# Four gated layers on one core: weights prepared in all eight steps of a layer with the scale applied in the split, input sums on VectorE, low parts on GpSimd

### What does this kernel compute?

```python
def _conv_ref(coeffs, W, b, threshold):
    gate = jax.nn.sigmoid(jnp.einsum('bcnd,ed->bcne', coeffs, W) + b)
    gated = coeffs * gate
    return jnp.where(jnp.abs(gated) < threshold, jnp.float32(0.0), gated)

def _gn(v, G=32, eps=1e-5):
    B_, H_, W_, C_ = v.shape
    g = v.reshape(B_, H_, W_, G, C_ // G)
    m = jnp.mean(g, axis=(1, 2, 4), keepdims=True)
    s = jnp.var(g, axis=(1, 2, 4), keepdims=True)
    return ((g - m) / jnp.sqrt(s + eps)).reshape(v.shape)

for i in range(4):
    x = x + _conv_ref(_gn(x), W[i], b[i], threshold[i])
```

### Which lines change?

The preparation of a quarter of the next layer's weight takes two steps in place of one and so runs through all eight steps of a layer, by new slot tables. Both halves of a quarter share one scale; GpSimd no longer multiplies the pieces by it in place, but ScalarE takes it as the scale of the copy that writes the high part, and VectorE as the scalar of a `scalar_tensor_tensor` that writes the low part. The sums T1 to T4 move from GpSimd to VectorE, and all low parts of the input go to GpSimd. Semaphores for stored weights are kept by part, and the reload follows a slot table. The sums for the scale are spread in the bank of another phase.

```diff
-LOW_ON_POOL = {(A11_B11, 1), (A12_B21, 1), (S2_T2, 0), (S2_T2, 1), (S1_T1, 0), (S3_T3, 0), (S3_T3, 1), (S4_B22, 1),
-               (A22_T4, 0), (A22_T4, 1)}
-
 T1, T2, T3, T4 = range(4)
-T_SLOT = {(T1, 0): -7, (T1, 1): -6, (T2, 0): -2, (T2, 1): 0, (T3, 0): 4, (T3, 1): 5, (T4, 0): 6, (T4, 1): 9}
-
-PREP_STEP = 1
-HIGH_WEIGHT_SLOT = [4, 6, 9, 11]
-LOW_WEIGHT_SLOT = [5, 6, 9, 11]
-COMBINE_SLOT = [4, 6, 8, 10]
+T_SLOT = {(T1, 0): -7, (T1, 1): -6, (T2, 0): -2, (T2, 1): 0, (T3, 0): 4, (T3, 1): 5, (T4, 0): 6, (T4, 1): 8}
+
+
+PREP_STEPS = 2
+SUM_WEIGHT_SLOT = [3, 4]
+SCALE_WEIGHT_SLOT = 6
+COMBINE_SLOT = [8, 11, SLOTS + 1, SLOTS + 4]
+HIGH_WEIGHT_SLOT = [7, SLOTS, SLOTS + 3, SLOTS + 7]
+LOW_WEIGHT_SLOT = [8, SLOTS + 1, SLOTS + 5, SLOTS + 8]
+STORE_WEIGHT_SLOT = [9, SLOTS + 2, SLOTS + 6, SLOTS + 9]
+LOAD_WEIGHT_SLOT = -5
+FIRST_LOAD_WEIGHT_SLOT = 1
+
+RELOAD_SLOT = [2, 4, 9, 8, 10, 12, 14]
...
-            engine.wait_ge(lo_pool if (phase, pair) in LOW_ON_POOL else lo_dve, low_count(step, phase, pair))
+            engine.wait_ge(lo_ready, split_pair(step, phase, pair))
...
+        def preps_of(slot, table):
+
+            found = []
+            for i, at in enumerate(table):
+                step, r = divmod(slot - at, SLOTS)
+                layer, t = divmod(step, layer_steps)
+                if r == 0 and 0 <= layer < LAYERS - 1 and t % PREP_STEPS == 0:
+                    found.append((layer + 1, t // PREP_STEPS, i))
+            return found
...
-                prep = prep_of(step)
-                if prep:
-                    for part, at in enumerate(LOW_WEIGHT_SLOT):
-                        if r == at + 1:
-                            store_split(*prep, part)
-                prep = prep_of(step + 1)
-                if prep and r == LOW_WEIGHT_SLOT[-1] + 1:
-                    sp.wait_ge(w_lo_ready, 4 * prep_index(*prep))
-                    load_piece(*prep, 0)
-                    load_piece(*prep, 1)
-                if r % 2 == 0 and r > 0 or r == 0:
-                    done, phase = (step, r // 2 - 1) if r > 0 else (step - 1, PHASES - 1)
-                    if 0 <= done < steps - 1 and done % layer_steps == layer_steps - 1:
+                for prep in preps_of(slot, STORE_WEIGHT_SLOT):
+                    store_split(*prep)
+                if slot == FIRST_LOAD_WEIGHT_SLOT:
+                    load_pieces(1, 0)
+                for layer, e, _ in preps_of(slot, [LOAD_WEIGHT_SLOT]):
+                    if (layer, e) != (1, 0):
+                        load_pieces(layer, e)
+                for phase, at in enumerate(RELOAD_SLOT):
+                    done, first = divmod(slot - at, SLOTS)
+                    if first == 0 and 0 <= done < steps - 1 and done % layer_steps == layer_steps - 1:
...
-                if part == 0:
-                    act.wait_ge(scaled_pieces, 2 * n + 2)
-                else:
+                act.wait_ge(w_scaled, n + 1)
...
-                nc.scalar.activation(to, src, ACT.Copy).then_inc(w_hi_ready, 1)
+                nc.scalar.activation(to, src, ACT.Copy, scale=w_scale[:, n % QUARTER:n % QUARTER + 1])\
+                    .then_inc(w_hi_ready, 1)
...
-                if prep and r == 0:
-                    sum_piece(*prep, 0)
-                    sum_piece(*prep, 1)
-                if prep:
-                    for part, at in enumerate(HIGH_WEIGHT_SLOT):
-                        if r == at:
-                            high_weights(*prep, part)
+                for prep in preps_of(slot, SUM_WEIGHT_SLOT):
+                    sum_piece(*prep)
+                for prep in preps_of(slot, HIGH_WEIGHT_SLOT):
+                    high_weights(*prep)
...
-            def low_part(step, phase, pair):
-                dve.wait_ge(hi_ready, split_pair(step, phase, pair))
-                q, rows = (PHASES * step + phase) % N_RING, slice(2 * pair, 2 * pair + 2)
-                nc.vector.tensor_tensor(n_lo[:, q, rows, :], low_source(step, phase, pair), n_hi[:, q, rows, :],
-                                        ALU.subtract).then_inc(lo_dve, 1)
...
+                top, inv, scale = w_max[:, r:r + 1], w_inv[:, r:r + 1], w_scale[:, q:q + 1]
+                nc.vector.tensor_reduce(top, spread_bank(layer, e)[:, 0:2 * P], AXIS.X, ALU.max)\
+                    .then_inc(w_max_ready, 1)
...
+            def wait_normed(step, quarter, pair):
+                dve.wait_ge(normed_act, norm_count(step, quarter, pair))
+
+            def t1(step, b):
+                wait_normed(step, B11, b)
+                wait_normed(step, B12, b)
+                if step > 0:
+                    wait_low(dve, step - 1, S3_T3, b)
+                nc.vector.tensor_tensor(t_a[:, 2 * b:2 * b + 2, :], normed(B12, step, b), normed(B11, step, b),
+                                        ALU.subtract).then_inc(t_ready[T1], 1)
+
+            def t2(step, b):
+                wait_normed(step, B22, b)
+                if step > 0:
+                    wait_low(dve, step - 1, A22_T4, b)
+                dve.wait_ge(t_ready[T1], t_count(step, b))
+                nc.vector.tensor_tensor(t_b[:, 2 * b:2 * b + 2, :], normed(B22, step, b), t_a[:, 2 * b:2 * b + 2, :],
+                                        ALU.subtract).then_inc(t_ready[T2], 1)
+
+            def t3(step, b):
+                wait_low(dve, step, S1_T1, b)
+                nc.vector.tensor_tensor(t_a[:, 2 * b:2 * b + 2, :], normed(B22, step, b), normed(B12, step, b),
+                                        ALU.subtract).then_inc(t_ready[T3], 1)
+
+            def t4(step, b):
+                wait_normed(step, B21, b)
+                wait_low(dve, step, S2_T2, b)
+                rows = t_b[:, 2 * b:2 * b + 2, :]
+                nc.vector.tensor_tensor(rows, normed(B21, step, b), rows, ALU.subtract).then_inc(t_ready[T4], 1)
...
-                nc.vector.tensor_tensor(lo, src, hi, ALU.subtract).then_inc(w_lo_ready, 1)
+                nc.vector.scalar_tensor_tensor(out=lo, in0=src, scalar=w_scale[:, n % QUARTER:n % QUARTER + 1], in1=hi,
+                                               op0=ALU.mult, op1=ALU.subtract).then_inc(w_lo_ready, 1)
...
-            low_part(0, A11_B11, 0)
             scale_weights(0, 2)
             scale_weights(0, 3)
             for e in range(QUARTER):
                 low_weights(0, e, 0)
...
-                if prep and r == 2:
-                    scale_weights(*prep)
-                for split in splits_of(slot, LOW_SLOT):
-                    if split[1:] not in LOW_ON_POOL:
-                        low_part(*split)
+                for layer, e, _ in preps_of(slot, [SCALE_WEIGHT_SLOT]):
+                    scale_weights(layer, e)
+                for at, (t, b) in in_slot(slot, T_SLOT, 0):
+                    if t == T1:
+                        t1(at, b)
+                    if t == T2:
+                        t2(at, b)
+                    if t == T3:
+                        t3(at, b)
+                    if t == T4:
+                        t4(at, b)
...
-                if prep:
-                    for part, at in enumerate(LOW_WEIGHT_SLOT):
-                        if r == at:
-                            low_weights(*prep, part)
+                for prep in preps_of(slot, LOW_WEIGHT_SLOT):
+                    low_weights(*prep)
...
-            def scale_piece(layer, e, h):
-                n = prep_index(layer, e)
-                pool.wait_ge(w_scaled, n + 1)
-                ap = flat(landing(layer, e, h))
-                nc.gpsimd.tensor_scalar(ap, ap, w_scale[:, n % QUARTER, h:h + 1], 1.0, ALU.mult, ALU.mult)\
-                    .then_inc(scaled_pieces, 1)
...
-                    pool.wait_ge(scaled_pieces, 2 * n + 2)
+                    pool.wait_ge(w_summed, 2 * n + 2)
...
-                scale_piece(0, e, 0)
-                scale_piece(0, e, 1)
-                if e == 1:
-                    low_part(0, A11_B11, 1)
+            low_part(0, A11_B11, 0)
+            low_part(0, A11_B11, 1)
+            coefficients(2)
+            coefficients(3)
+            low_part(0, A12_B21, 0)
...
-                    if split[1:] in LOW_ON_POOL:
-                        low_part(*split)
-                for at, (t, b) in in_slot(slot, T_SLOT, 0):
-                    if t == T1:
-                        t1(at, b)
-                    if t == T2:
-                        t2(at, b)
-                    if t == T3:
-                        t3(at, b)
-                    if t == T4:
-                        t4(at, b)
+                    low_part(*split)
                 post = post_of(slot - 1)
                 if post:
                     add(*post)
                 for at, b in placed(slot, AGGREGATE_SLOT):
                     coefficients(BATCHES * at + b)
-                if prep and r == 2:
-                    scale_piece(*prep, 0)
-                    scale_piece(*prep, 1)
-                if prep:
-                    for order, at in enumerate(COMBINE_SLOT):
```

(135 more changed lines are left out.)

1 line of the change is left out of this document (removed).

### What did one profiled run look like?

The page is one execution under the profiler, slowest core; times in us unless marked ns, Lnnn a source line. Parts: engine busy times, 40 slices in busy tenths (PEclk is TensorE's granted clock), DMA queues, the critical chain, the costliest instruction groups (busy, mean ns, idle before and its releaser), DMA issues. The chain is left out here.

```text
span 2566.4 us, 32764 instructions
## 1 busy us (share of the span) xinstructions
PE 2367.4 (92%) x10816; PEld 1060.5 (41%) x10816; DVE 2045.3 (80%) x2660; ACT 1991.7 (78%) x3458; POOL 1937.0 (75%) x1446
## 2 busy tenths in 40 slices
PE   4498898999999889999999998899999999999997
PEld 2143343344444334344444443344444444444443
DVE  5688898887778888887877898888787877777864
ACT  5887777788778777788888777778878887779873
POOL 4977877787777678777777877887777777777773
PEclk9699999999999999999999999999999999999998
DMA  4367577766877666877687777568778766677645
GB/s 148 97 167 183 155 211 184 180 181 154 246 221 203 187 169 165 211 171 193 170 243 193 195 194 203 156 179 206 175 196 253 184 161 158 175 195 193 163 113 131
DMA packets 244202, 465.64 MB, mean 181 GB/s; under 512 B 16448, under 2 KB 37952, under 8 KB 244032
## 3 DMA queue, kind: packets, MB, share of 16 engines
q1 hardware_dynamic: 174400, 329.32, 37.7%
q0 software_dynamic: 69632, 134.23, 31.4%
HBM read 307.25 MB, written 156.24 MB: 181 GB/s over the span
## 5 line engine op out<-in xcount | busy, mean ns | idle before, releaser
L450 PE MATMUL banks<-n_hi,w_hi 128*128 128x512 f16 x3584 | 1368.2, 382 | 132.5 <-POOL n_lo L875 81.4
L450 PE MATMUL banks<-n_lo,w_hi 128*128 128x512 f16 x3584 | 1366.8, 381 | 0.0
L450 PE MATMUL banks<-n_hi,w_lo 128*128 128x512 f16 x3584 | 1366.7, 381 | 0.0
L539 ACT ACTIVATE n<-xs,coef 128x128 f32<-128x128 f32 x2048 | 848.9, 497 | 12.7 <-DVE coef L724 12.7
L450 PEld LDWEIGHTS banks<-n_hi,w_hi 128*128 128x128 f16 x3584 | 352.2, 98 | 586.5 <-POOL n_lo L875 112.4
L521 ACT ACTIVATE banks<-banks,bias,z_scale 128x512 f32<-128x512 f32 x512 | 361.5, 742 | 277.7 <-DVE banks L649 273.8
L450 PEld LDWEIGHTS banks<-n_hi,w_lo 128*128 128x128 f16 x3584 | 352.6, 98 | 428.8 <-issue 10.4
L450 PEld LDWEIGHTS banks<-n_lo,w_hi 128*128 128x128 f16 x3584 | 352.5, 98 | 417.9 <-issue 9.1
L869 POOL DMA_DIRECT2D gated<-out_t x192 | 237.8, 1239 | 251.6 <-DVE gated L695 249.5
L695 DVE SCALAR_TENSOR_TENSOR gated<-banks,threshold,gated 128x1024 f32<-128x1024 f32 x256 | 328.4, 1283 | 92.2 <-ACT banks L529 88.9
L529 ACT ACTIVATE banks<-gated 128x1024 f32<-128x1024 f32 x256 | 260.9, 1019 | 152.1 <-DVE gated L688 152.1
(11 more groups left out here) (75 smaller groups left out, 1847.4 us busy)
## 6 DMA issues: line engine op xcount, KB each, us to landing
out_t<-gated SPq DMA_DIRECT2D x256, 512.0 KB, 5.8
xs<-out_t SPq DMA_DIRECT2D x192, 512.0 KB, 5.6
gated<-out_t POOLq DMA_DIRECT2D x192, 512.0 KB, 7.1
xs<-x_t SPq DMA_DIRECT2D x64, 512.0 KB, 5.3
gated<-x_t POOLq DMA_DIRECT2D x64, 512.0 KB, 7.3
landed<-w_t SPq DMA_DIRECT2D x26, 512.0 KB, 5.7
w_split<-split_hi SPq DMA_DIRECT2D x84, 128.0 KB, 5.2
w_split<-split_lo SPq DMA_DIRECT2D x84, 128.0 KB, 2.2
```

The lines of the kernel that those rows point to most:

```text
L450: last = nc.tensor.matmul(banks[:, bank(step, phase, e // 2).start + e % 2, :], w[:, phase, e, k * P:(k + 1) * P], n[:, quarter, k, :], st ...
L539: last = nc.scalar.activation(of_sample(to, s), of_sample(src, s), ACT.Identity, scale=coef[:, b % 2, 0, col:col + 1], bias=coef[:, b % 2, ...
```

### How long did it take before?

| | before |
|---|---|
| median of 3 runs | 2568.3 us (2563.14 to 2573.93) |
| profiled execution, its own time | 2567.93 us |
| its span | 2566.4 us |
| mean granted TensorE clock | 0.982 of full |
| TensorE busy | 2367.4 us (92%) |
| VectorE busy | 2045.3 us (80%) |
| ScalarE busy | 1991.7 us (78%) |
| GpSimd busy | 1937.0 us (75%) |
| DMA | 181 GB/s over the span |

### Did it help?

Run time went down by 3.8%.

| | before | after |
|---|---|---|
| median | 2568.56 us | 2470.66 us |
| ratio, 95% interval | | 0.9618 [0.9597, 0.9638] |
| span of the profiled execution | 2566.4 us | 2469.3 us |
| mean granted TensorE clock | 0.982 | 0.988 |
| busy: TensorE / VectorE | 2367.4 / 2045.3 us | 2345.4 / 2157.9 us |

The kernel became 3.8% faster. The first fence is the windows view of the kernel after, for a stretch of the second layer and one of the last layer. They answer to the earlier trace rows.

A forecast was written before the change was run, and what follows sets the result against it. TensorE was taken to set the pace at 72.4 us a step without preparation, preparing steps being slowed by late VectorE and GpSimd lists. 2568 - 97 (preparing steps) - 6 (start) = 2465 us, range 2420 to 2560.

The forecast's parts named there:

- The loss in preparing steps: Twelve preparing steps of the first three layers lose 12.2 us each on TensorE, some 145 us; 97 come back.
- The 2 us lost in each of 24 steps: After the change, VectorE's tight list, also waiting for GpSimd, still costs some 2 us per step, 48 us.
- GpSimd's relief: Eight sums leave GpSimd per step and four low parts come: about 11 us less, so low parts should be on time.
- VectorE, narrow but fitting,: VectorE, with eight sums and half a preparation, stands at 65 to 70 us in a step of 72.4.
- The start: TensorE's 37.4 us gap at the kernel's start gets 6 us shorter without scaling on GpSimd.
- The other side: VectorE contends with GpSimd, needs over 80 us in each of 32 steps, about 2600 us; slower given chance 0.13.

### Why was the prediction right?

**The main cause** is that the preparation of a quarter of a weight takes two steps in place of one. With that part of the change alone the kernel took 2473.3 us, against 2470.7 for the whole change and 2568 before. The forecast of 2465 us was 6 us low, the size of a term for the start that did not come. The run with the spreading alone still had the new reload of the weights and one scale for both halves of a quarter. The reload is not the gain: the last step of a layer and the first of the next took 146.6, 146.7 and 145.1 us together before and 148.6, 148.4 and 148.2 in that run. One scale shortens an instruction of VectorE by about 1.9 us in each preparation, 23 us of its time in all; no run shows what that alone is worth.

Why a step with a whole quarter's preparation is long is shown in part. In the kernel before, the low parts of the weights stand still beside GpSimd. With copies in their place that read one input, and the subtraction left out, the kernel took 2528.1 us against 2565.3, so 37 us hang on that. In the kernel before, ScalarE also waits, once in each of the twelve preparations, until the part before has been stored from the one split buffer (us in all, times, longest):

```profile
ACT split_hi L595 <- DMA w_split<-split_hi: 47.0, 12, 4.7
```

With the spreading alone this wait is gone, and so is VectorE's wait of 82 us in all for the high parts and the stores. No run takes these waits out by themselves, so their share of the gain stays open.

**The loss in preparing steps** was read as 12.2 us in each of twelve steps, 145 us, because TensorE started fewer matmuls there; of it the forecast left 48 us, 2 us in each of 24 steps. Step by step in the timeline, 626 us for eight steps, against 580 at the 72.5 us of the last layer, make 139 us in three layers; 594 us after leave 42. So 97 us came back where 97 were forecast. That the two agree so closely is luck: the twelve preparing steps lost 149 us, and the step behind each four of them took only about 68 us, which the forecast did not count. The 2 us lost in each of 24 steps, an estimate without a row behind it, measured 1.7. The granted clock in a preparing stretch rose from 0.97 to 1.00.

**GpSimd's relief** was a step of the argument that the runs did not bear out: the forecast took GpSimd, 11 us lighter in each step, as the reason that low parts would come on time. GpSimd did become lighter, 1574 in place of 1937 us, but with the sums left on GpSimd, the preparation spread and the scale in the split the kernel took 2456.3 us, and with the sums moved, the preparation spread and GpSimd's scaling kept it took 2440.3. By their ratios to the kernel before, the whole change is 12 and 28 us slower than these two. Its two smaller parts help where the preparation is crowded into one step (2508.9 us without spreading, against 2565 before on the same chip), and each helps a little on top of the spreading (by the same ratios the scale in the split about 15 us, the moved sums about 31), but together they gain nothing over spreading alone.

**VectorE, narrow but fitting,** was right: 65 to 70 us of work were forecast for a step of 72.4, and 213 us busy for 1066 matmuls make 67 us for the 336 of a step. The eight sums took 1.53 us in the mean, costed at 1.61. What was left unsaid is that much of this is standing still: with the weights' low parts made by an instruction that reads one input and leaves out the subtraction, 1.2 us in place of 4.0, the changed kernel took 2433.8 us.

**The start** was to be 6 us shorter without scaling on GpSimd. It was not. The last combination of the first layer's weights on GpSimd ended at 89.1 us, against 89.4 before: there ScalarE's high part, VectorE's low part and GpSimd's combination wait for each other in turn, and scaling was no part of that chain. TensorE's gap shrank by 2 us, from 37.4 to 35.2, and with GpSimd's scaling kept and the rest changed it was 34.0. A wait of 5.8 us for a low part came new.

**The other side** named contention between VectorE and GpSimd, at over 80 us a step. The contention is there, as the 4.0 us show, but at 67 us it left room.

**Why the two smaller parts do not add up** was seen in the timelines. In nine of the twelve preparations of the changed kernel GpSimd's low part starts 0.06 us before the sum T4 on VectorE, and T4 and the first low part of the weight take 3.1 us each. With GpSimd's scaling passes back T4 comes first, and both take 1.2 us. The nine steps in which this order changes fall from 679 to 643 us together, and the steps behind them stay (667 and 665). That is more than the 28 us, and the first steps of the layers lose 7 us of it again. No run changes the order alone, so that it is the cause is read from the traces and not isolated. With the sums back on GpSimd, and its scaling left out, the same nine steps take 647 us and those behind them 680; why was not followed further.

### What carries over to other kernels?

Where background work makes a few steps long while others leave the pacing engine full, spread it over all steps before moving it between engines: here that alone gave 3.7% of the 3.8. Moving work between VectorE and GpSimd has a price beyond its rows, because here VectorE's instructions with two inputs in SBUF and GpSimd's delayed each other; look at the spread of durations of one shape (1.3 to 9.5 us for one in the kernel before) and at what runs beside the long ones. When parts of a change are made together, time each alone: here leaving out either of two parts made the kernel faster, by 12 and by 28 us, and leaving out both did not.

### What did the runs show of the hardware?

A VectorE instruction with two inputs in SBUF stood still while GpSimd worked on tensors in SBUF: the same low part of a weight took 1.2 to 1.3 us at its shortest and 9.54 us beside three GpSimd instructions and a DMA issue that followed one another without a gap. An instruction with one input took 1.2 us in the same place of the list. It goes both ways: GpSimd's one-column instructions took 1.28 and 2.13 us beside VectorE's sums and 0.23 to 0.27 us in most other places. In the changed kernel 0.06 us between two starts separated the engine that went first from the one that stood still. The Trainium skill, in SBUF — State Buffer, section "Who interferes with whom", says that a VectorE instruction with two SBUF inputs contends with a GpSimd instruction that reads SBUF, that one with at most one SBUF input outside the two-port modes does not, and that issue order decides who blocks; the traces agree, with the 1.2 us of the one-input instruction and the two orders shown above. The 9.54 us go further than one instruction: VectorE did not get its turn between them.

A second surprise: the `tensor_scalar` on the largest weight sums, `w_max`, took 1.67 us in the mean for two columns before and 0.15 us for one column after. In the kernel before it took 1.9 to 2.2 us in the twelve preparations and 0.17 us twice at the start; with one column it took 0.15 us in every preparation, also with the spreading alone. No run isolates this.
